# Selective scan on one core: dt rows of two images side by side in DRAM, and a decay record whose bank border lies between channels

### What is the reference?

```python
def _selective_scan(xp, dt, A, Bm, Cm):
    def step(h, inp):
        x_t, dt_t, B_t, C_t = inp
        dA = jnp.exp(dt_t[..., None] * A)
        h = dA * h + (dt_t * x_t)[..., None] * B_t[:, None, :]
        y_t = jnp.einsum('bdn,bn->bd', h, C_t)
        return (h, y_t)
    ...
xz = x @ W_in
xp, z = jnp.split(xz, 2, axis=-1)
Bm, Cm = jnp.split(xp @ W_x, 2, axis=-1)
dt = jax.nn.softplus(xp @ W_dt + b_dt)
A = -jnp.exp(A_log)
y = _selective_scan(xp, dt, A, Bm, Cm) + xp * D
y = y * jax.nn.silu(z)
return y @ W_out
```

### What does the change do?

The DRAM tensor of dt rows holds two images side by side, [pair, 12 rows, 96 channels, 2 images, 37 tokens]. One store writes the rows of two images, and one load (again to two partition groups) reads them; both are issued for every second image. Each of the two slots of the tile in SBUF holds a pair, 14,208 bytes per partition. The matmuls read one image of it: 37 columns per channel, 74 apart. The decay record starts at column 31 of its two banks, so that the border lies between channels 12 and 13: the matmuls have 481 and 407 columns instead of 512 and 376.

```diff
-    bc_d = nc.dram_tensor("bc_rows", [B, ROWS, P, T], BF16).ap()
+    F1 = BANK // T
+    AT = BANK - F1 * T
+    bc_d = nc.dram_tensor("bc_rows", [B // 2, ROWS, P, 2, T], BF16).ap()
...
-        rows = sb3("rows_bc", [64, 2, P * T], BF16)
+        rows = sb3("rows_bc", [64, 2, P, 2, T], BF16)
...
         def decay_ps(n):
-            return bank(2 * (n % 3), 2)[:, 0:COLS]
+            return bank(2 * (n % 3), 2)[:, AT:AT + COLS]
...
-                def store(b):
-                    sp.dma_start(bc_d[b].rearrange("r p t -> p r t"),
-                                 parts[:, :, :, b * T:(b + 1) * T].rearrange("p i k t -> p (i k) t")
-                                 ).then_inc(s_wr[b % 2], 16)
-
-                def load(b):
+                def store(r):
+                    sp.dma_start(bc_d[r].rearrange("r p i t -> p r (i t)"),
+                                 parts[:, :, :, 2 * r * T:2 * (r + 1) * T].rearrange("p i k t -> p (i k) t")
+                                 ).then_inc(s_wr[r % 2], 16)
+
+                def load(r):
                     for g in range(2):
-                        sp.dma_start(rows[32 * g:32 * g + ROWS, b % 2, :],
-                                     bc_d[b].rearrange("r p t -> r (p t)")).then_inc(s_rd[b % 2], 16)
+                        sp.dma_start(rows[32 * g:32 * g + ROWS, r % 2, :, :, :].rearrange("r p i t -> r (p i t)"),
+                                     bc_d[r].rearrange("r p i t -> r (p i t)")).then_inc(s_rd[r % 2], 16)
...
                 for b in range(B):
-                    sp.wait_ge(s_wr[b % 2], 16 * (b // 2 + 1))
-                    from_one(sp, s_pdt, STEPS * (b - 1))
-                    load(b)
+                    r = b // 2
+                    if b % 2 == 0:
+                        sp.wait_ge(s_wr[r % 2], 16 * (r // 2 + 1))
+                        from_one(sp, s_pdt, 2 * STEPS * (r - 1))
+                        load(r)
                     if b == 0:
                         for j in range(1, STEPS // 2):
                             load_x(0, j)
-                    if b + 2 < B:
-                        store(b + 2)
+                    if b % 2 == 1 and r + 2 < B // 2:
+                        store(r + 2)
...
-                    if c == 0:
-                        pe.wait_ge(s_rd[b % 2], 32 * (b // 2 + 1))
+                    pr = b // 2
+                    if c == 0 and b % 2 == 0:
+                        pe.wait_ge(s_rd[pr % 2], 32 * (pr // 2 + 1))
                     from_one(pe, s_sc, n - 2)
-                    at = (c % (STEPS // 2)) * COLS
-                    for g, (x0, x1) in enumerate(((0, BANK), (BANK, COLS))):
+                    at = (c % (STEPS // 2)) * GRP
+                    for g, (f0, f1) in enumerate(((0, F1), (F1, GRP))):
                         r = slice(32 * g, 32 * g + ROWS)
-                        mm = pe.matmul(decay_ps(n)[:, x0:x1], sel[r, c // (STEPS // 2), :],
-                                       rows[r, b % 2, at + x0:at + x1], start=True, stop=True)
+                        mm = pe.matmul(decay_ps(n)[:, f0 * T:f1 * T], sel[r, c // (STEPS // 2), :],
+                                       rows[r, pr % 2, at + f0:at + f1, b % 2, :], start=True, stop=True)
```

### What does the profiler show before the change?

The page is one execution under the profiler, slowest core; times in us unless marked ns, Lnnn a source line. Parts: engine busy times, 40 slices in busy tenths (PEclk is TensorE's granted clock), DMA queues, the critical chain, the costliest instruction groups (busy, mean ns, idle before and its releaser), DMA issues. The chain is left out here.

```text
span 830.1 us, 12025 instructions
## 1 busy us (share of the span) xinstructions
PE 601.8 (72%) x4691; PEld 420.3 (51%) x4691; DVE 497.9 (60%) x610; ACT 333.4 (40%) x474; POOL 424.1 (51%) x313
## 2 busy tenths in 40 slices
PE   1869912556665556675772789999997887769997
PEld 1535600212222122221342779999974665459996
DVE  5043746789899988999826686434212564274542
ACT  0430443444545445454324524453302334355440
POOL 0020416688999989989725535555405011036441
PEclk9968965565557555556695899999985998759998
DMA  4040179999999999999434013220002000032200
GB/s 118 1 88 3 20 63 180 200 220 224 225 232 223 224 228 229 227 227 229 108 101 137 1 34 102 79 84 0 1 1 28 1 2 2 9 113 65 70 15 22
DMA packets 60468, 85.77 MB, mean 103 GB/s; under 512 B 35448, under 2 KB 49316, under 8 KB 60420
## 3 DMA queue, kind: packets, MB, share of 16 engines
q1 hardware_dynamic: 59344, 84.43, 46.5%
q10 hardware_dynamic: 1076, 0.68, 0.3%
HBM read 82.36 MB, written 2.73 MB: 103 GB/s over the span
## 5 line engine op out<-in xcount | busy, mean ns | idle before, releaser
L771 DVE TENSOR_TENSOR_SCAN hs<-PS,xs 128x888 f32<-128x888 f32 x128 | 248.9, 1993 | 48.3 <-POOL xs L748 29.1
L748 POOL TENSOR_TENSOR xs<-xs,bb 128x888 f32<-128x888 f32 x128 | 242.2, 1921 | 51.4 <-DMA xs<-x_rows 51.3
L725 ACT ACTIVATE PS<-PS,a_neg 128x864 f32<-128x864 f32 x128 | 122.1, 956 | 145.4 <-PE PS L648 145.2
L1243 POOL TENSOR_TENSOR moe_hid_lo<-moe_hid,moe_hid_hi 128x592 fp32r<-128x592 f32 x72 | 109.8, 1550 | 112.1 <-ACT moe_hid_hi L1415 111.2
L648 PE MATMUL PS<-rows_bc,sel 12*128 12x512 bf16 (+1 forms) x256 | 70.6, 506 | 130.1 <-DVE hs L771 98.4
L648 PEld LDWEIGHTS PS<-rows_bc,sel 12*128 12x128 bf16 x256 | 13.3, 98 | 190.9 <-DVE hs L771 132.0
L1288 PE MATMUL PS<-moe_x_hi,moe_w_hi 128*128 128x296 f32 x288 | 89.0, 319 | 21.6 <-DVE moe_x_lo L1456 15.9
L662 PE MATMUL PS<-hs,c_diag 128*32 128x192 f32 x1184 | 102.5, 482 | 0.0
L1305 PE MATMUL PS<-moe_w_hi,moe_hid_hi 128*128 128x192 f32 (+1 forms) x360 | 97.3, 270 | 0.9 <-DVE moe_gT L1530 0.9
L1421 ACT ACTIVATE moe_hid<-PS,VB 128x592 f32<-128x592 f32 x72 | 54.4, 756 | 108.1 <-PE PS L1288 99.2
L1305 PE MATMUL PS<-moe_w_lo,moe_hid_hi 128*128 128x192 f32 (+1 forms) x360 | 97.3, 270 | 0.0
(11 more groups left out here) (240 smaller groups left out, 808.1 us busy)
## 6 DMA issues: line engine op xcount, KB each, us to landing
xs<-x_rows SPq DMA_DIRECT2D x128, 444.0 KB, 9.9
moe_w<-in_L_ffn_w SPq DMA_DIRECT2D x8, 576.0 KB, 5.1
moe_w<-in_L_ffn_w SPq DMA_DIRECT2D x8, 384.0 KB, 3.4
moe_w<-in_L_ffn_w SPq DMA_DIRECT2D x16, 192.0 KB, 3.9
rows_bc<-bc_rows SPq DMA_DIRECT2D x32, 83.2 KB
moe_w<-in_L_ffn_W SPq DMA_DIRECT2D x8, 288.0 KB, 3.1
img<-in_x SPq DMA_DIRECT2D x3, 576.0 KB, 6.6
moe_w<-in_L_ffn_W SPq DMA_DIRECT2D x8, 192.0 KB, 2.5
```

Source lines behind the costliest of these rows:

```text
L725: act.activation(d, d, ACT.Exp, scale=a_neg[:, 0:1]).then_inc(s_da, 1)
L748: pool.tensor_tensor(x, x, bb[:, b % 2, :].unsqueeze(1).to_broadcast([128, GRP, T]), ALU.mult).then_inc(s_u, 1)
L771: dve.tensor_tensor_scan(hs[:, b % 2, :, :, c].rearrange("p f t -> p (f t)"), decay_ps(n), xs[:, c, :], 0.0, ALU.mult, ALU.add).then_inc(s ...
L1243: pool.tensor_tensor(hid_p[s][1][:, m, :], hid[(s * MC + m) % 3][:, :], hid_p[s][0][:, m, :].bitcast(F32), ALU.subtract).then_inc(s_hlo, 1)
```

### How fast was the old version?

| | |
|---|---|
| median of 3 runs | 835.47 us (830.27 to 840.33) |
| the profiled execution | 832.1 us, span 830.1 us, mean granted clock 0.776 |
| busy over the span: PE, DVE, ACT, POOL | 601.8, 497.9, 333.4, 424.1 us |
| scan (L771), 128 times | 248.9 us busy, 1993 ns each, idle before it 48.3 us |
| x times B (L748), 128 times | 242.2 us busy, 1921 ns each, idle before it 51.4 us, 51.3 of it until x_rows landed |
| exp of the decay (L725), 128 times | 122.1 us busy, 956 ns each |
| spread of dt (L648), 256 matmuls | 70.6 us busy |
| GB/s moved, slices of 20.75 us from 124.5 us on | 180 200 220 224 225 232 223 224 228 229 227 227 229 |
| issues of x_rows loads, dt row loads, dt row stores | 128 of 444.0 KB, 32 of 83.2 KB, 16 of 83.2 KB |

### What was predicted before the run?

Transfers were taken to bound the scan stage. Winning 3.5 us at the start and 4.5 us from later stores, less 1 us for the larger first load, gave 7 us: 828 us, range 820 to 835.

### What happened to the run time?

New time over old: 1.0098, so slower.

The kernel with the change takes 840.66 us (median of 20 runs), the kernel before 834.77 us (20 runs). The ratio is 1.0098, 95% interval 1.0074 to 1.0123. It leaves out the runs over 1.5% above the fastest of their kernel, and so gives 8 us where the medians of all runs are 5.9 us apart. So the kernel is 6 to 8 us slower, where 7 us faster was forecast.

What follows compares the result with a forecast made beforehand.

Steps and rivals of the forecast that it cites:

- That transfers bound the scan stage: Scan stage, 132 to 413 us: the scan waits for POOL, POOL for x_rows, 51.3 us in all; cap 20 us shorter.
- a piece costs nearly the same at 148 bytes as at 74: Row stores: half of them go, each still of 1152 pieces, at nearly the same cost per piece despite 148 bytes.
- every low rate was put down to stores: Scan stage windows: 176 GB/s with two stores of dt rows, 215 with one, 231 at the end with none.
- 3.5 us at the start: Stall of 5.14 us before image 1: two stores during image 0 go, one comes in image 1; 3 to 4 us won.
- 4.5 us from later stores: Rest of the scan stage: six later stores go, at 0.3 to 1.2 us each; 2 to 7 us won.
- the load of two images was priced once: Before the first scan: the first load of rows carries 170 KB more, about 0.8 us at 220 GB/s, and the scan waits.
- The prediction's rival: Scan waits for late rows: double loads overrun 2 us for each of eight pairs, about 850 us; slower by over 1%: 0.06.
- the matmuls are off the path: Scan stage: matmuls of 481 and 407 strided columns add no time, as POOL, not ScalarE, ends these scan waits.

### Why was the prediction wrong?

It forecast 828 us, from a cheaper store of dt rows; the kernel took 840.66, 6 to 8 us more than before instead of 7 less. The main cause: the rows of two images now come as one burst of loads, both copies at once, and the x loads queued behind it come late. This costs 1.3 to 2.3 us at each of seven pairs, and where the two copies lie, at partitions 0 to 11 and 32 to 43, is part of the cost. The prediction priced that load once, at the first scan, and at nothing afterwards.

1. **That transfers bound the scan stage** was right. Ended after the scan stage, the kernel with the change took 438.27 us and the one without 428.66, and VectorE's idle time grew by 9.1 us with GpSimd's wait for the x rows (9.2 us), while the scan stayed at 1993 ns.

2. **That a piece costs nearly the same at 148 bytes as at 74** was right in size: 18.2 ns against 15.1 by the packet records of the two kernels ended after the scan stage. Half the pieces take 10.5 us of each DMA engine's time instead of 17.4.

3. **The step that failed first: every low rate was put down to stores.** From windows at 176 GB/s with two stores, 215 to 229 with one and 231 with none, the prediction won 3.5 us at the start and 4.5 us from later stores.
   - At the start this was right. The window 131 to 148 us of the kernel before held a load of rows too, but two stores in a row are dear by themselves: in a kernel whose 74-byte stores go out in twos, 10 us around two of them and no load moved 133 GB/s, where 227 is usual, a loss of about 4 us. The change took this away: the window moved 224 GB/s, and the stall ahead of image 1 fell from 5.14 to 0.83 us.
   - Later it was wrong. A load of rows went with every store, and the two windows of the kernel before with a load and no store moved 225 and 231 GB/s, hardly other than those with both (223 to 227). So fewer stores had little to give. After the change the two kinds fall apart: windows with a load and no store moved 195 and 196 GB/s, one with a store of two images and no load 223. What slows this kernel is the loads, which the change makes twice as long.

4. **The step that decided: the load of two images was priced once, at 0.8 us ahead of the first scan, and at nothing for the seven pairs behind it.** Seven windows of 8 us, from the start of each such load, moved 162 to 189 GB/s in the kernel with the change; against 227 this is an estimated 1.3 to 2.3 us each, 12 us together. A load of one image without a store beside it lost 0 to 1 us by the same estimate (the last two loads of the kernel before, complete and ended after the scan stage), so one load for two images costs more than two loads for one each. In the two kernels ended after the scan stage the same estimate gives 16 us for these loads, and 10 us for all loads and stores of rows of the kernel before, the two stores in a row included: 6 us more, and from the first scan to the last it took 6.2 us longer.
   The same kernel with the two copies loaded an image apart took 424.8 us instead of 438.3 (12 us less by the ratios, give or take 5, as the chips differ), with the same bytes, packets and number of loads. Cutting the same burst into packets of half the length left it at 437.7. In the burst each packet of 14,208 bytes took 1492 ns, with 12 at a time 1091 on average (the first load, still of 24, included). So it is the burst of both copies, not the length of a packet. The prediction's rival, a loss of 2 us ahead of each pair, had the place and nearly the size; but it was not the scan waiting for the rows, it was GpSimd waiting for x rows queued behind them.

5. **Where the copies lie is part of it.** The rows go to partitions 0 to 11 and 32 to 43. With the second copy at 64 to 75 the kernel with the change, ended after the scan stage, took 424.3 us, against 435.6 on the same chip unedited, and the kernel before 423.8, down from 428.7 on another chip. The seven windows of 8 us from the start of a later load of two images moved 190 to 206 GB/s, an estimated loss of 0.7 to 1.3 us each, where those of the unedited kernel on that chip moved 148 to 187. So the change costs 9.6 us where the copies lie 32 apart, and 0.6 us where they lie 64 apart; by the ratios to the complete kernel on each chip, which are the safer ones here, it is 9.3 and 3.3 us, each give or take some 4. What is left of the 3.3 us is open. By the Trainium skill, page "SBUF — State Buffer", section "Door 1: The DMA port swizzle", partitions 32 apart share a port and partitions 64 apart don't, so both copies go through three of 16 ports, and the move doubles that. The times agree. An estimate by that page: at 435/16 = 27 GB/s a port, 24 packets of 14,208 bytes need 4.2 us through three ports; from first to last such packet the traces show 5.0 to 8.3 us. With the copy moved they show 4.0 to 6.9, not half, and the packets fell only from 1427 to 1322 ns: the measurement decides, and the ports are not all that slows a packet. By the Trainium skill, page "DMA: Bandwidth & Descriptors", section "Why a DMA increments its semaphore by 16 and not by 1", a load runs on the largest number of engines, up to 16, that divides its outer sizes on both sides, which for 12 rows is 12; the traces here don't tell the engines apart, so no run shows it.

6. **What the cheaper stores won could not be kept.** In the later half of the stage the kernel after went from the start of an even image to that of the odd one in 15.9 to 16.2 us, without a stall, at the pace of the scans, and from there to the next even one in 17.9 to 19.7 us (before: 17.0 to 17.8, the last one 16.3). The x tile has one buffer per step, and the next load waits for its scans, so transfers can't run ahead in the cheap image to pay for the dear one. This is read from the periods, not shown: a deeper buffer was not tried.

7. **The first load** was priced, but too low: 0.8 us. From the first store of rows to the first scan the kernels ended after the scan stage took 13.5 us and, with rows of two images in the first load, 15.8, which is 2.3 us more. Image 2 also gave back part of what was won ahead of image 1 (its stall went from 1.99 to 3.84).

8. **That the matmuls are off the path** was right: the new bank border alone gave a ratio of 0.9998 (0.9955 to 1.0041).

The profiled execution of the kernel after would have misled by itself: its stage from first store to last scan was only 2 us longer, and 8 us of its span lay behind the stage, where TensorE had a stretch at the lower clock, 1.2 GHz, in the first mixture of experts. Medians of the kernels ended after the scan stage, 9.6 us apart, put the loss into or ahead of that stage.

### What carries over to other kernels?

Where loads with one buffer per step set the pace, fewer and larger transfers beside them are no gain in themselves: what counts is how long one burst holds up the load behind it, so spread the same bytes evenly over the steps. Before a low rate is put down to a store, look for a window that holds the store alone. And when a tile is loaded twice, to two groups of partitions, try the place of the second group: 64 instead of 32 partitions away took 11 us off one of these kernels and 5 to 7 off the other, for a few edited numbers.

### What did the runs show of the hardware that was not expected?

- The same 170 KB of rows, loaded as 12 packets to partitions 0 to 11 or 32 to 43, took 793 to 1130 ns a packet, by the means of 14 such loads; 24 packets to both at once took 1276 to 1673 ns in three executions, and the rate around them was 118 to 189 GB/s.
- Two stores of 1152 pieces of 74 bytes one behind the other, together with loads for pairs, took the kernel ended after the scan stage from 428.7 to 474.5 us. 10 us around two such stores moved 133 GB/s, 8 us around a load for a pair 135, and the queue between them 227. One store of 1152 pieces of 148 bytes, alone, left it at 218.
- TensorE's granted clock in the first mixture of experts was 0.50 for a 10 us window of one execution and 1.00 at the same place of the other, and what follows the scan stage took 8 us longer.
